# A state-space layer and a ternary feed-forward layer in one kernel: the carried state laid out with its 21 rows on partitions

## The diff under test

The state's rows now lie on partitions and its channels along the free axis. `chunk_Q` swaps the operands of its matmul: two matmuls of 512 channels in place of eight with 21 columns, and from chunk 1 on they add to what two PSUM banks already hold, so that the sum over the chunks is kept there and VectorE no longer adds. `make_V` is one product of that sum with the moments, over 21 partitions and 1024 columns, and its result is what `ssm_state` reads; `transpose_V` and `VT_evict` are gone. The seven rows that don't change (`const_rows`) and the table of moments (`state_moments`) are made by VectorE between the factors of chunks 0 and 1, from rows that two f32 matmuls spread over partitions (`moment_rows`); ScalarE copies the constant rows once for the second buffer. `make_V(1)` moves behind the statistics of chunks 2 and 3. The states' constants lie in rows 32 to 38, so `ssm_state` contracts over 39 rows.

```diff
@@ VectorE
 def make_V(c):
     dv.wait_ge(s_Q, c)
-    if c == 1:
-        dv.tensor_copy(S3[:, :, :], q3).then_inc(s_S, 1)
-    else:
-        dv.tensor_tensor(S3[:, :, :], S3[:, :, :], q3, ALU.add).then_inc(s_S, 1)
-    dv.drain()
     if c >= 2:
-        dv.wait_ge(s_vtr, c - 1)
-    dv.tensor_tensor(v3[c % 2][:, :, 0:NR], S3[:, :, :], m3[:, :, :],
+        dv.wait_ge(s_ssm, c - 1)
+    dv.tensor_tensor(VT[c % 2][0:NR, :], pQ[0:NR, :], mT[0:NR, :],
                      ALU.mult).then_inc(s_vm, 1)
...
-for i in range(2):
-    dv.tensor_tensor(v3[i][:, :, NR:NR + NKX], mom.rearrange("p k b -> p b k"), ...)
-    dv.tensor_tensor(v3[i][:, :, NR + NKX:NR + NKX + 1], D8.unsqueeze(2), ...)
-for k in range(NKX):
-    inst = dv.tensor_tensor(m3[:, :, r0:r0 + k + 1], mom[:, k, :]...)
+def const_rows():
+    dv.wait_ge(s_mom, 1)
+    dv.wait_ge(d_gb, 32)
+    dv.tensor_tensor(VT[0][RC:KV, :], pQ[RC:KV, :], mT[RC:KV, :],
+                     ALU.mult).then_inc(s_vm, 1)
+def state_moments():
+    dv.tensor_tensor(mT[0:NR, :], pQ[0:NR, :], mT[0:NR, :],
+                     ALU.mult).then_inc(s_mT, 1)
 make_u(0)
+const_rows()
+state_moments()
 make_u(1)
-make_V(1)
 stats(2)
 stats(3)
 dv.drain()
 aggregate(1)
 finish_pair(1)
+make_V(1)
 finish_pair2(1)
 make_V(2)
@@ TensorE
 def chunk_Q(c):
     te.wait_ge(s_u, c + 1)
-    if c >= 1:
-        te.wait_ge(s_S, c)
-    for b in range(8):
-        inst = te.matmul(pQ[:, b * NR:(b + 1) * NR],
-                         xn[c % 4][:, b * 128:(b + 1) * 128], cQs[c % 2][:, :],
-                         start=True, stop=True)
+    if c == 0:
+        te.wait_ge(s_mT, 1)
+    else:
+        te.wait_ge(s_vm, c + 1)
+    for hf in range(2):
+        cs = slice(hf * 512, (hf + 1) * 512)
+        inst = te.matmul(pQ[0:NR, cs], cQs[c % 2][:, :], xn[c % 4][:, cs],
+                         start=(c == 0), stop=True,
+                         skip_group_check=True)
     inst.then_inc(s_Q, 1)
-def transpose_V(c):
...
 def ssm_state(c):
-    te.wait_ge(s_vt, c + 1)
+    te.wait_ge(s_vm, c + 1)
+    if c == 1:
+        te.wait_ge(s_vc, 1)
     for b in range(8):
         inst = te.matmul(pY[:, b * 128:(b + 1) * 128],
-                         VTs[c % 2][:, (b // 2) * 128:(b // 2 + 1) * 128],
-                         wv[b % 2][:, c * 128:(c + 1) * 128],
+                         VT[c % 2][0:KV, b * 128:(b + 1) * 128],
+                         wv[0:KV, c * 128:(c + 1) * 128],
                          start=False, stop=(b % 4 == 3))
...
+def moment_rows():
+    te.wait_ge(s_mev, 1)
+    te.wait_ge(d_D, 16)
+    for hf in range(2):
+        o = NKX * NMR + hf * KV
+        inst = te.matmul(pQ[0:KV, hf * 512:(hf + 1) * 512],
+                         cC[0:NMR + 2, o:o + KV], mrow[0:NMR + 2, :],
+                         start=True, stop=True)
+    inst.then_inc(s_mom, 1)
...
 transpose_x(0)
-transpose_V(0)
+moment_rows()
 transpose_x(1)
-chunk_Q(0)
...
 ssm_local(0)
 ssm_state(0)
-transpose_V(1)
-chunk_Q(1)
+chunk_Q(0)
 ssm_local(1)
 ssm_state(1)
+chunk_Q(1)
 transpose_x(2)
-transpose_V(2)
@@ ScalarE
-VT_evict(0)
 xT_evict(1)
+copy_const()
 yT_evict(0)
-VT_evict(1)
...
     if c + 2 < M:
         xT_evict(c + 2)
-    if c + 1 < M:
-        VT_evict(c + 1)
```

More of the change, by code:

```diff
@@ L26 @@
 NV = NR + NKX + 1
-RW = 64
+RC = 32
+KV = RC + NKX + 1
 LAM0 = math.exp(-8.0)
@@ L41 @@
 NMR = 2 * NKX
-CW = (NKX + 1) * NMR
+CW = NKX * NMR + 2 * KV
 RWID = 3 * 512 + 3 * 128
@@ L99, in _host_constants @@
             cC[64 * hf:64 * hf + 64, k * NMR + 2 * k + hf] = 1.0
-    cC[0:NMR, NKX * NMR:] = np.eye(NMR)
+    for hf in range(2):
+        sel_h = cC[:, NKX * NMR + hf * KV:NKX * NMR + (hf + 1) * KV]
+        for r, (k, j) in enumerate(PAIRS):
+            sel_h[2 * k + hf, r] = 1.0
+        for k in range(NKX):
+            sel_h[2 * k + hf, RC + k] = 1.0
+        sel_h[NMR + hf, RC + NKX] = 1.0
     cS = np.zeros((2 * NU, 2 * NU * 128))
@@ L118, in build_nc @@
     rows_in = din("rows", [2, RWID])
-    par_in = din("par", [128, NF + 24])
+    par_in = din("par", [128, NF])
+    gb_in = din("gb", [2, D])
     wo_in = din("wo", [4, 128, 2048])
@@ L193, in build_nc @@
     gm = [at(f"gm{k}", D, BF16, a_H1 + 16384 + 2048 * k) for k in range(NU + 1)]
[L194 to L197, removed]
+    VT = [at(f"VT{i}", D, BF16, a_H1 + 26624 + 2048 * i) for i in range(2)]
+    mT = at("mT", D, F32, a_R)
     cQs = [at(f"cQsb{i}", NR, BF16, a_H1 + 32064 + 64 * i) for i in range(2)]
@@ L202, in build_nc @@
     PF = at("PF", (NU + 1) * 128, F32, a_H2 + 28672)
-    wv = [at("wv0", M * 128, BF16, a_H2 + 24576), at("wv1", M * 128, BF16, a_R)]
+    wv = at("wv", M * 128, BF16, a_H2 + 24576)
     PP = [at(f"PP{i}", (NU + 1) * 128, BF16, a_R + 4096 + 1280 * i) for i in range(2)]
@@ L262, in build_nc @@
     junk = at("junk", 2048, BF16, a_MB)
-    cID = at("cIDb", 128, BF16, a_ID)
     def small(name, cols, dt=F32):
@@ L278, in build_nc @@
     sb = small("sb", M)
-    par = small("pars", NF + 24)
-    b1s = par[:, 0:NF]
-    gam8, bet8, D8 = (par[:, NF + 8 * i:NF + 8 * i + 8] for i in range(3))
+    b1s = small("b1s", NF)
     ab1 = small("ab1", NP)
@@ L301, in build_nc @@
     xbank = [pX[:, 0:512].bitcast(F16), pX[:, 512:1024].bitcast(F16)]
-    vbank = pQ[:, 512:1024].bitcast(BF16)
     st = ExitStack()
@@ L384, in build_nc @@
         s_Q = sem("s_Q")
-        s_S = sem("s_S")
         s_vm = sem("s_vm")
-        s_vtr = sem("s_vtr")
-        s_vt = sem("s_vt")
+        s_vc = sem("s_vc")
+        s_mT = sem("s_mT")
+        d_D = sem("d_D")
+        d_gb = sem("d_gb")
         s_ssm = sem("s_ssm")
@@ L433, in _ @@
                 sy.dma_start(lBC[:, :], abc_in.ap()[:, 512:1536]).then_inc(d_abc, 16)
+                sy.dma_start(mrow[NMR:NMR + 2, :],
+                             rows_in.ap()[:, 1024:1536]).then_inc(d_D, 16)
                 sy.wait_ge(d_lA, 16)
@@ L569, in _ @@
             def _(gp):
[L570 to L574, removed]
+                gp.memset(wv[0:RC, :], 0.0)
+                gp.memset(VT[0][0:RC, :], 0.0)
+                gp.memset(VT[1][0:RC, :], 0.0).then_inc(s_zero, 1)
                 gp.dma_start(cID16[:, :], cID_in.ap()).then_inc(d_cid, 16)
@@ L579, in _ @@
                 gp.wait_ge(s_zero, 1)
-                gp.dma_start(wv[0][0:NV, :], cWE_in.ap()).then_inc(d_we, 16)
-                gp.dma_start(wv[1][RW:RW + NV, :], cWE_in.ap()).then_inc(d_we, 16)
+                gp.dma_start(wv[0:NR, :], cWE_in.ap()[0:NR, :]).then_inc(d_we, 16)
+                gp.dma_start(wv[RC:KV, :], cWE_in.ap()[NR:NV, :]).then_inc(d_we, 16)
+                gp.dma_start(mT[0:NR, :], bc_row(gb_in, 0, NR)).then_inc(d_gb, 16)
+                gp.dma_start(mT[RC:KV, :], bc_row(gb_in, D, NKX + 1)).then_inc(d_gb, 16)
                 gp.wait_ge(d_x[1], 16)
@@ L642, in _ @@
                 ac.dma_start(cC[:, :], cC_in.ap()).then_inc(d_cC, 16)
-                ac.dma_start(par[:, :], par_in.ap()).then_inc(d_par, 16)
+                ac.dma_start(b1s[:, :], par_in.ap()).then_inc(d_par, 16)
                 ac.wait_ge(s_cst, 1)
@@ L686, in xT_evict, with copy_const @@
                                   AF.Copy, bias=0.0, scale=1.0).then_inc(s_xTev, 1)
[L688 to L693, removed]
+                def copy_const():
+                    ac.wait_ge(s_vm, 1)
+                    ac.activation(VT[1][RC:KV, :], VT[0][RC:KV, :], AF.Copy, bias=0.0,
+                                  scale=1.0).then_inc(s_vc, 1)
                 def abs1(n):
@@ L749, in _ @@
                 xT_evict(2)
-                VT_evict(2)
                 xT_evict(3)
@@ L806, in gelu_part @@
                                   bias=b1s[:, f:f + 1]).then_inc(s_gelu, 1)
+                ac.wait_ge(d_par, 16)
                 for f in range(NF):
@@ L948, in _ @@
                 finish_pair(0)
[L950 to L953, removed]
                 def make_u(c):
@@ L1254, in chunk_Q @@
                     te.wait_ge(s_u, c + 1)
-                    if c >= 1:
-                        te.wait_ge(s_S, c)
-                    for b in range(8):
-                        inst = te.matmul(pQ[:, b * NR:(b + 1) * NR],
-                                         xn[c % 4][:, b * 128:(b + 1) * 128], cQs[c % 2][:, :],
-                                         start=True, stop=True)
-                    inst.then_inc(s_Q, 1)
-                def transpose_V(c):
[L1264 to L1270, removed]
+                    if c == 0:
[7 more added lines that the diff above has]
+                                         skip_group_check=True)
+                    inst.then_inc(s_Q, 1)
                 def ssm_local(c):
@@ L1325, in moment @@
                         inst.then_inc(s_mrow, 1)
-                def moment_columns():
+                def moment_rows():
                     te.wait_ge(s_mev, 1)
[L1329 to L1332, removed]
+                    te.wait_ge(d_D, 16)
+                    for hf in range(2):
+                        o = NKX * NMR + hf * KV
```

(22 more changed lines are left out.)

## The computation

```python
def step(h, u):                       # state: 1024 channels x 64
    h = dA * h + dB * u[..., None]
    y = jnp.einsum('dn,bdn->bd', C_param, h) + D_param * u
    return (h, y)
...
xn = _layernorm(x, axis=-1)
attn = xn + scan(step over time, of layernorm(xn) * gamma + beta) @ W_out.T + b_out
ffn  = gelu(xn @ ternary(W1).T + b1) @ ternary(W2).T + b2
x = x + attn + ffn
```

## The kernel as it stood

| | before |
|---|---|
| time, median of 3 runs | 563.86 us (561.91 to 646.47) |
| profiled execution: its own time / span | 562.62 us / 561.0 us |
| TensorE busy | 535.9 us (96%) |
| VectorE busy | 391.1 us (70%) |
| ScalarE busy | 293.5 us (52%) |
| chain that ended last, share of the span | PE 76%; DVE 8%; DVEq 6%; ACT 5%; issue 3% |

### Profiler output for the unedited kernel

How to read it: one execution, slowest core, us unless ns; L and a number is a source line. 1 busy time by engine, 2 the same in 40 slices (tenths; PEclk the granted TensorE clock), 3 DMA queues, 4 the chain that set the end, 5 groups by cost and what they waited for, 6 DMA issues and landing times.

```text
span 561.0 us, 9397 instructions; the slowest of 8 cores (556.9 to 561.0 us)
## 1 busy us (share of the span) xinstructions
PE 535.9 (96%) x3228; PEld 270.1 (48%) x3228; DVE 391.1 (70%) x565; ACT 293.5 (52%) x357; POOL 109.3 (19%) x115
## 2 busy tenths in 40 slices
PE   4788999999999999999999999989999999999997
PEld 0376766677444444444344444433444444444443
DVE  5688888875699965659986559998456383554733
ACT  3668899998635889877777785312110202011000
POOL 7000000000100097678670000011101001010000
PEclk9889999999999999999999999998999999999999
DMA  7979998949879997722224962058745547364411
GB/s 204 190 233 326 309 310 281 314 148 337 284 232 327 385 321 279 227 76 81 99 99 151 311 237 76 0 149 206 167 137 92 162 100 182 113 118 151 75 76 75
DMA packets 21918, 107.17 MB, mean 191 GB/s; under 512 B 3014, under 2 KB 3014, under 8 KB 14576
## 3 DMA queue, kind: packets, MB, share of 16 engines
q1 hardware_dynamic: 15844, 86.79, 47.7%
q0 software_dynamic: 5728, 19.69, 15.7%
q10 hardware_dynamic: 300, 0.09, 0.1%
HBM read 92.19 MB, written 16.78 MB: 194 GB/s over the span
## 4 chain that ended last, share of the span: by engine, by line
PE 76%; DVE 8%; DVEq 6%; ACT 5%; issue 3%; DMA 1%; SPq 0%; ACTq 0%
PE pX L1467 10%; PE pY L1467 9%; PE pW L1304 7%; PE pW L1467 7%; PE pQ L1467 6%; PE pY L1280 5%; PE pQ L1404 4%; PE pX L1404 4%; PE pW L1404 4%; PE pY L1404 4%; PE pY L1418 3%; PE pX L1418 3%; DVE bs L1137 3%; PE pQ L1418 2%; PE pW L1418 2%
## 5 line engine op out<-in xcount | busy, mean ns | idle before, releaser
L632 POOL DMA_DIRECT2D xr<-scr_yw x16 | 13.7, 854 | 213.0 <-ACT xr L852 213.0
L1304 PE MATMUL pW<-woT,yT 128*128 128x512 bf16 x240 | 54.2, 379 | 0.3 <-ACT yws L724 0.3
L962 DVE TENSOR_TENSOR u<-xn,gm 128x1024 bf16<-128x1024 f16 x80 | 49.5, 686 | 0.3 <-issue 0.2
L1280 PE MATMUL pY<-PP,u 128*128 128x128 bf16 x640 | 40.3, 225 | 0.9 <-ACT yT L717 0.9
L852 ACT ACTIVATE xr<-xr,sb,sa 128x1024 f32<-128x1024 f32 x16 | 19.9, 1244 | 38.8 <-DMA xr<-x 38.8
L1280 PEld LDWEIGHTS pY<-PP,u 128*128 128x128 bf16 x640 | 37.9, 101 | 1.2 <-issue 0.9
L1304 PEld LDWEIGHTS pW<-woT,yT 128*128 128x128 bf16 x240 | 22.7, 98 | 25.4 <-issue 0.5
L846 ACT ACTIVATE fold<-pW 128x512 f32<-128x512 f32 x4 | 2.4, 598 | 61.6 <-PE pW L1467 61.6
L589 POOL DMA_DIRECT2D scr_yw<-yws x16 | 9.3, 580 | 129.3 <-ACT yws L724 129.3
L846 ACT ACTIVATE fold<-pQ 128x512 f32<-128x512 f32 x4 | 2.4, 598 | 52.4 <-PE pQ L1467 52.4
L1404 PE MATMUL pQ<-xT,w1q 128*128 128x512 f16 x128 | 28.9, 379 | 0.6 <-DVE w1q L1044 0.6
(11 more groups left out here) (219 smaller groups left out, 1139.7 us busy)
## 6 DMA issues: line engine op xcount, KB each, us to landing
p<-w SPq DMA_DIRECT2D x16, 1024.0 KB, 9.4
g<-w SPq DMA_DIRECT2D x15, 1024.0 KB, 9.3
kr<-w SPq DMA_DIRECT2D x14, 1024.0 KB, 12.8
gx<-x SPq DMA_DIRECT2D x16, 512.0 KB, 7.1
scr_yw<-yws POOLq DMA_DIRECT2D x16, 512.0 KB, 8.1
xr<-x SPq DMA_DIRECT2D x16, 512.0 KB, 4.3
xr<-scr_yw POOLq DMA_DIRECT2D x16, 512.0 KB, 6.0
out<-xr SPq DMA_DIRECT2D x15, 512.0 KB, 3.4
```

Source lines behind the costliest of these rows:

```text
L632: gp.dma_start(xr[i][:, :], scr_yw.ap()[e * 128:(e + 1) * 128, :], accum_op=ALU.add).then_inc(d_acc[i], 16)
L962: dv.tensor_tensor(u[c % 2][k][:, :], xn[c % 4][:, :], gm[k][:, :], ALU.mult)
L1280: te.matmul(pY[:, bs], u[c % 2][k][:, bs], PP[c % 2][:, k * 128:(k + 1) * 128], start=(k == 0 and b == 4 * hb), stop=False)
L1304: inst = te.matmul(pO[i][:, hf * 512:(hf + 1) * 512], yT[i % 2][:, b * 128:(b + 1) * 128], woT[:, q:q + 512], start=(b == 0), stop=(b == 7))
```

## On the chip

New time over old: 1.0119, so slower.

The changed kernel takes 570.05 us (median of 5 runs; 569.13 to 609.53), against 562.71 us for the kernel before on the same chip: a ratio of 1.0119, 95% interval 1.0097 to 1.0141, that is about 6.7 us more. It is slower by more than the measurement is uncertain and by less than 2%.

What follows compares the result with a forecast made beforehand. The prediction took VectorE, not TensorE, to set the changed loop, and VectorE to be the limit ahead of it. Its terms, +2.5 - 0.5 - 0.5, made about 1.5 us more: 565.5 us, range 561.5 to 570.

Steps and rivals of the forecast that it cites:

- the loop and its end: Chunk loop and what follows it: 0.5 us gained in each, after 2.5 us lost ahead of the loop.
- the loss ahead of the loop: Before the loop, where VectorE is the limit: two new 1.2 us products and the first state's wait lose about 2.5 us.
- That nothing would move by over 2%, and that the sum would be a loss: Whole kernel: about 1.5 us more; chances 89% within 2%, 4% faster and 7% slower by over 2%.
- TensorE needs about 0.3 us less for two chunks: Chunk loop: transposes and their wait go, 0.81 us; four 512-column matmuls replace 16 small ones, 0.48 more for two chunks.
- VectorE, with a product of 1.2 us, would set the loop at its old pace: Chunk loop: one 1.2 us product replaces addition and product, 0.5 us more a chunk, nearly all eating VectorE's present waits.
- gain 0 to 2 us: Chunk loop: with VectorE setting it and its pace staying about where it is, the loop gains 0 to 2 us.
- The first state waits behind the statistics: Ahead of the loop: the first state waits behind the statistics, part of the about 2.5 us lost there.
- Some 0.5 us gained behind the loop: Behind the loop: ScalarE's absolute values come some 0.5 us earlier because a copy is gone.
- The way to slower, a product of 2.4 us: Chunk loop: the 1,024-column product takes 2.4 us, VectorE sets every chunk, about 583 us; slower by over 2%: 7%.

## Afterwards

### Why the prediction was wrong

The main cause, first: the kernel became 1.2% slower because the new layout of the state, 21 rows over 1,024 columns, gives VectorE more columns to go through and TensorE smaller weights at which it stops. With matmuls widened to the whole array, the state's product cut to 640 columns and the products for the constants cut to 64, the kernel took 0.9995 of the time before (0.9981 to 1.0008). (That kernel also leaves out part of the state and of the constants: it prices the costs and is not a mended form.) By parts, in the traces: 5.1 us lost ahead of the contribution of chunk 4, 2.4 us from there to chunk 14, 0.2 us behind. Two steps of the forecast failed: the loop and its end, put at 1.0 us gained, lost 2.6 us, as TensorE's stops were not in the sum; and the loss ahead of the loop, put at 2.5 us, was 5.1.

- **That nothing would move by over 2%, and that the sum would be a loss**, was right, but the loss was forecast at 1.5 us and measured at some 6.7, just past the upper end of the range.
- **TensorE needs about 0.3 us less for two chunks: wrong, and the step that failed in the loop.** The transposes and their wait went as forecast. But the contribution took 0.53 us where two matmuls of 512 columns were put at 0.43, and the local matmuls, the state and the transposes of x, which stream as many columns as before, took 0.09 to 0.10 us more each. TensorE stops at each change between 128x128 weights and weights of 21 columns or 39 rows; four a chunk. Two chunks took 14.85 us instead of 14.4. With the weights widened to 128 columns and 128 rows the four steps fell back to 0.44, 2.23, 0.46 and 0.45 us; with the rows alone widened, only the two around the state did. The forecast priced matmuls one by one, from their moving columns, and did not look at the stationary side.
- **VectorE, with a product of 1.2 us, would set the loop at its old pace: the size of the product was right (1.21 us), who sets the loop was not.** TensorE set it, since its stops made it slower than VectorE. With the stops taken away the round through ScalarE and VectorE did set it, at 14.65 us for two chunks, 0.2 more than before the change; and with the product cut to 0.81 us as well, two chunks took 14.10. So the "gain 0 to 2 us" was not there even without the stops (chunks 4 to 14 in 73.0 us, 71.8 before the change), and is there without stops and longer product (70.5 us).
- **Ahead of the loop about 2.5 us are lost, for two new products: right in mechanism, half in size, the other step that failed.** The two new products of 1.2 us are there; cutting them to 64 columns brought chunk 4 forward by 2.6 us. Left out were two terms. The longer product of the state is counted by the forecast in the loop, where slack would take it, but ahead of the loop VectorE has no slack, and chunks 1 to 4 paid 0.47 us each; cutting the product by 0.40 us gave back 1.9 us, 1.6 of them by its length alone. And VectorE waits 0.7 us for the f32 matmuls that spread the moments; that was read in the trace, and no run took it out.
- **The first state waits behind the statistics:** it does, 2.4 us, but that is no cost of its own. Put back ahead of the statistics, the wait moved to the transposes (2.6 us, for normalised rows), chunk 4 came no sooner, and the kernel took 1.0124 of the time before, as against 1.0119.
- **Some 0.5 us gained behind the loop: not there.** The copy that is gone is gone, but the end of the loop took 17.71 us instead of 17.54, since TensorE with its stops was what ended last; without the stops it took 17.28.
- **The way to slower, a product of 2.4 us,** did not come: 1.21.

What was not tried: a form of the change that keeps its gain, such as f32 matmuls made shorter or the products given to an engine that is idle there.

### What to carry to other kernels

Before swapping the operands of a matmul or shortening its contraction, look at the size of the weights of what stands ahead of it and behind it in the same stream: a group whose weights use less of the array can cost time in its neighbours, where no line of the change is, and padding with zeros took the cost of these steps away. For VectorE count columns, not elements: the same 21,504 numbers on 21 partitions took 1.21 us as one product, and 0.33 us each for two steps on 128 partitions. And price a longer step separately where the engine has slack and where it has none; the average hides the few chunks ahead of a loop.

### What the runs showed that was not expected

A change between whole and partly used weights cost 0.09 to 0.10 us each way, at 21 of 128 columns as at 39 of 128 rows, at a granted clock of 1.00; it shows only as steps that take longer, never as a wait with a releaser. And a wait ahead of the loop was followed by a stretch at the lower clock: TensorE idle from about 36.8 to 39.2 us in the changed kernel, then a granted clock of 0.50 (the level of 1.2 GHz) to about 46 us, in which the first projection took 5.18 us instead of 3.62. Windows of the changed kernel (from:to, length, busy us of PE, PEld, DVE, ACT and POOL with instructions, granted clock, share and GB/s of the DMA engines):

```profile
37.00:39.20 2.20, 0.00 (x1) 0.03 (x2) 1.75 (x6) 1.36 (x3) 0.00 (x0) 0.98 0.01 4
39.20:41.00 1.80, 1.80 (x10) 0.85 (x10) 0.17 (x1) 1.80 (x3) 0.00 (x0) 0.50 0.35 100
...
43.00:46.00 3.00, 3.00 (x8) 1.06 (x7) 3.00 (x7) 3.00 (x4) 0.00 (x0) 0.51 0.95 199
```

What that stretch costs in the end was not isolated. With the constants' products alone cut to 64 columns it did not appear there (the matmuls of chunk 1's state took 0.60 us, not 1.01); chunk 4 then came 2.6 us earlier, of which the products themselves, 0.22 and 0.21 us in place of 1.22 and 1.21, make 2.0. But such a stretch can come at another place: with the matmuls alone widened, and with all three costs taken out, TensorE waited about 2.05 us for normalised rows at 50 and at 46 us, and the second projection behind that took 5.30 us. So the marks ahead of chunk 4 hold the clock as well as the lengths of steps.
